# Merging with one operand in PSUM, and a projection moved into the next norm's block

## The edit

The merging keeps each row as two halves of 512 columns, one in SBUF and one in PSUM, and every max and min reads one operand from each; the sign change writes its result to PSUM. GpSimd's products of the last four units wait until the scores are written, and VectorE's first two pairs run ahead of the wait for them. Three matmuls whose result is not used follow the last unit. In the first norm VectorE multiplies the broadcast in PSUM with the centred values and writes H. The projection of attention and its addition run in the block of the second norm, in PSUM banks 4 to 7.

```diff
...
         Entry = namedtuple("Entry", "flags draw turn prepare complete made")
-        Again = namedtuple("Again", "spread take multiply taken")
+        Again = namedtuple("Again", "spread multiply taken")
         Tail = namedtuple("Tail", "flags multiply activate combine side")
...
-            g = loaded, moved, centred, squared, held, var_rdy, std_rdy, inv, spread, scaled, normed, spread2, taken, multiplied = sems(
+            g = loaded, moved, centred, squared, held, var_rdy, std_rdy, inv, spread, scaled, normed, spread2, taken = sems(
                 f"norm{'even' if int(tag[1:]) % 2 == 0 else 'odd'}",
-                "loaded moved centred squared held var_rdy std_rdy inv spread scaled normed spread2 taken multiplied")
+                "loaded moved centred squared held var_rdy std_rdy inv spread scaled normed spread2 taken")
             with ExitStack() as st:
...
-                def take_again(act, c):
-                    act.wait_ge(spread2, c + 1)
-                    act.activation(twice[:, cs(c)], again(c), ACT.Copy).then_inc(taken, 1)
-
-                def multiply_again(pool, c):
-                    pool.wait_ge(taken, c + 1)
-                    pool.wait_ge(held, c + 1)
-                    pool.tensor_tensor(twice[:, cs(c)], twice[:, cs(c)], xc[:, cs(c)], ALU.mult).then_inc(multiplied, 1)
-                again_steps = Again(spread_again, take_again, multiply_again, taken) if twice is not None else None
+                def multiply_again(dve, c):
+                    dve.wait_ge(spread2, c + 1)
+                    dve.tensor_tensor(twice[:, cs(c)], xc[:, cs(c)], again(c), ALU.mult).then_inc(taken, 1)
+                again_steps = Again(spread_again, multiply_again, taken) if twice is not None else None
                 with nc.Block() as block:
...
                             def _(pool):
-                                if twice is not None:
-                                    then.side(pool, again_steps)
-                                else:
-                                    then.side(pool)
+                                then.side(pool)
...
                     def _(act):
-                        if entry is not None:
+                        if entry is not None and entry.made is not None:
                             act.wait_ge(entry.made, 1)
...
                             act.wait_ge(armed, ARMED)
-                        if twice is not None:
-                            then.activate(act, finish, again_steps)
-                        elif then is not None:
+                        if then is not None:
                             then.activate(act, finish)
...
                         if then is not None:
-                            then.combine(dve, scale)
-                            if entry is not None:
+                            if twice is not None:
+                                then.combine(dve, scale, again_steps)
+                            else:
+                                then.combine(dve, scale)
+                            if entry is not None and entry.complete is not None:
                                 entry.complete(dve)
...
-
-        def project_add(tag, weights, sources, dst):
-            g = summed, added = sems("project", "summed added")
-            with nc.Block() as block:
-                @block.tensor
-                def _(pe):
-                    for c in range(NCH):
-                        for j, w in enumerate(weights):
-                            last = pe.matmul(bank[c], w, sources[j][:, cs(c)], start=(j == 0), stop=(j == len(weights) - 1))
-                        last.then_inc(summed, 1)
-
-                @block.vector
-                def _(dve):
-                    for c in range(NCH):
-                        dve.wait_ge(summed, c + 1)
-                        dve.tensor_tensor(dst[:, cs(c)], dst[:, cs(c)], bank[c], ALU.add).then_inc(added, 1)
-            clear(g)
...
             ARMED = 16 * (len(attention_weights(0)) + 1)
+            att = sb("A_att", [P, T], stack=st)
             for l in range(LAYERS):
...
                     V = sb("A_V", [P, NT * HEADS * DH], stack=sa)
-                    att = sb("A_att", [P, T], stack=sa)
                     V3 = V[:, :].rearrange("p (g w) -> p g w", w=DH)
...
-                        def combine(dve, scale):
+                        def combine(dve, scale, again=None):
                             def rest(n):
...
                                         scale(2 + h)
+                                    if c in (1, 2) and again is not None:
+                                        again.multiply(dve, 2 * (c - 1) + h)
                             rest(2 * NCH - 1)
-                        def side(pool, again=None):
+                        def side(pool):
                             for n in range(2 * NCH):
...
                                 pool.tensor_tensor(KL[:, h, cs(c)], kf[:, h, :], KH[:, h, cs(c)], ALU.subtract).then_inc(k_rest, 1)
-                                if 3 <= n < 3 + NCH and again is not None:
-                                    again.multiply(pool, n - 3)
-
-                        def activate(act, finish, again=None):
+
+                        def activate(act, finish):
                             finish(0)
...
                                         finish(2 + h)
-                                    if c == 1 and again is not None:
-                                        again.take(act, h)
-                                    if c == 2 and again is not None:
-                                        again.take(act, 2 + h)
                                 act.wait_ge(v_rdy, c + 1)
...
                                        (mask[:].bitcast(U16), a["c_window"].rearrange("p (v n) -> p v n", v=2))]))
-                    project_add("A3", [wo[:]], [att], H)
-
...
                         add(NCH - 1)
-                    layer_norm("n2", H, XL, g2[:, 0:1], b2n[:, 0:1],
+                    summed, = sems("project", "summed")
+
+                    def spare(sp):
+                        sp.wait_ge(summed, NCH)
+
+                    def project(pe):
+                        for c in range(NCH):
+                            pe.matmul(bank[4 + c], wo[:], att[:, cs(c)], start=True, stop=True).then_inc(summed, 1)
+
+                    def attend(dve, moved):
+                        for c in range(NCH):
+                            dve.wait_ge(summed, c + 1)
+                            dve.tensor_tensor(H[:, cs(c)], H[:, cs(c)], bank[4 + c], ALU.add).then_inc(moved, 1)
+
+                    layer_norm("n2", H, XL, g2[:, 0:1], b2n[:, 0:1], entry=Entry([summed], spare, project, attend, None, None),
                                then=Stage(g, fetch, side if l + 1 == LAYERS else None, multiply, activate, combine))
...
-            def step_views(i, low, high, next_low, next_high, c):
+            def next_bit(i):
                 p, k = half_steps[i]
-                n = half_steps[i + 1][0] // 2 if k == 1 else k // 2
+                return half_steps[i + 1][0] // 2 if k == 1 else k // 2
+
+            def step_views(k, n, mirror, low, high, next_low, next_high, c):
                 lo = low.rearrange("p (m c n) -> p m c n", c=2, n=n)[:, :, c, :]
                 hi = high.rearrange("p (m c n) -> p m c n", c=2, n=n)
-                hi = hi[:, :, 1 - c, ::-1] if k == p and k > 2 else hi[:, :, 1 - c, :] if k == p and k > 1 else hi[:, :, c, :]
+                hi = hi[:, :, c, :] if not mirror else hi[:, :, 1 - c, ::-1] if n > 1 else hi[:, :, 1 - c, :]
                 to = (next_low, next_high)[c]
...
                         unit(u)
+                    for _ in range(3):
+                        pe.matmul(bank[3], fold[:], XL[:, 0:CH], start=True, stop=True)
                     pe.wait_ge(copied, NU)
...
                         pool.wait_ge(copied, u + 1)
+                        if u == NU - AFTER:
+                            pool.wait_ge(chosen, 2)
                         pool.tensor_tensor(hall_of(u), hall_of(u), gate_of(u), ALU.mult).then_inc(joined, 1)
...
                             dve.wait_ge(compared, 4 * i + 1)
+                        p, k = half_steps[i]
                         for c in range(2):
-                            lo, hi, dlo, dhi = step_views(i, lows[i % 2], highs[i % 2], lows[1 - i % 2], highs[1 - i % 2], c)
+                            lo, hi, dlo, dhi = step_views(k, next_bit(i), k == p and k > 1, lows[i % 2], highs[i % 2], lows[1 - i % 2], highs[1 - i % 2], c)
                             dve.tensor_tensor(dlo, lo, hi, ALU.max).then_inc(compared, 1)
...
                     dve.wait_ge(compared, 4 * LAST + 3)
-                    step(dve.tensor_scalar(FAB[0:E, 0, :], runs[E:P, :], -1.0, None, ALU.mult))
-                    dve.tensor_tensor(FAB[0:E, 1, :], runs[0:E, :], FAB[0:E, 0, :], ALU.max)
-                    step(dve.tensor_tensor(FAB[E:P, 1, :], runs[0:E, :], FAB[0:E, 0, :], ALU.min))
```

(29 more changed lines are left out.)

## What the kernel has to compute

```python
# first layer, two times
xl = _ln(x, ln1_g, ln1_b)
q, k, v = xl @ wq + bq, xl @ wk + bk, xl @ wv + bv      # 2 heads of 64, rotary on q and k
att = softmax(q @ k.T / sqrt(64)) @ v
x = x + att @ wo
xl2 = _ln(x, ln2_g, ln2_b)
hid = xl2 @ w1 + b1
x = x + (hid * sigmoid(1.702 * hid)) @ w2
# around it: x + first_layer(layernorm(x))
...
# last layer: 64 experts, groups of 64 tokens, K = 16
router_scores = softmax(xt @ Wr + br)
order = argsort(-router_scores, axis=0)                 # each expert sorts all 2,048 tokens
group_score = sorted_vals.reshape(Tq, G, En).sum(axis=1)
_, top_flat = top_k(group_score.reshape(-1), Tq * K)    # the best groups are chosen
fs = where(mask, router_scores, 0.0)
fs = fs / (fs.sum(-1) + 1e-6)
out = einsum(silu(up) * gate * fs, Wdown) + fs @ bdown
```

## Where the time went without the edit

| | |
|---|---|
| time, median of 3 runs | 1230.8 us (1225.18 to 1231.56) |
| the profiled execution | 1232.77 us, span 1231.0 us |
| TensorE busy | 1087.0 us (88%) |
| VectorE busy | 851.8 us (69%) |
| ScalarE busy | 617.5 us (50%) |
| GpSimd busy | 522.7 us (42%) |

### Its profile

How to read it: one execution, slowest core, us unless ns; L and a number is a source line. 1 busy time by engine, 2 the same in 40 slices (tenths; PEclk the granted TensorE clock), 3 DMA queues, 4 the chain that set the end, 5 groups by cost and what they waited for, 6 DMA issues and landing times. The chain is left out here.

```text
span 1231.0 us, 29467 instructions
## 1 busy us (share of the span) xinstructions
PE 1087.0 (88%) x11677; PEld 699.6 (57%) x11677; DVE 851.8 (69%) x1511; ACT 617.5 (50%) x1416; POOL 522.7 (42%) x453
## 2 busy tenths in 40 slices
PE   6799899899897879998887999876998989968898
PEld 4588635688444448644446854533665444443897
DVE  5788557787457978534897733797466589998555
ACT  3566445665435669443668913401564368844100
POOL 1676302676106975312995530033343047744000
PEclk9899999999999989999998999998998999988899
DMA  3200000200002210011220000000000011100001
GB/s 83 80 1 2 10 5 18 80 2 2 1 1 60 60 31 3 2 71 34 53 60 6 3 16 14 12 5 4 4 4 3 14 24 19 21 9 1 14 28 53
DMA packets 52791, 28.08 MB, mean 23 GB/s; under 512 B 35474, under 2 KB 46268, under 8 KB 52284
## 3 DMA queue, kind: packets, MB, share of 16 engines
q1 hardware_dynamic: 52668, 26.36, 8.7%
HBM read 17.17 MB, written 1.05 MB: 15 GB/s over the span
## 5 line engine op out<-in xcount | busy, mean ns | idle before, releaser
L371 POOL TENSOR_TENSOR A_pr<-A_pr,A_rs 128x1024 f32<-128x1024 f32 x64 | 121.2, 1895 | 57.4 <-DVE A_rs L438 57.4
L475 ACT ACTIVATE A_pr<-psb,A_nm 128x1024 f32<-128x1024 f32 x64 | 71.2, 1112 | 49.5 <-DVE A_nm L432 49.2
L428 DVE TENSOR_REDUCE A_mx<-psb 128x1 f32<-128x1024 f32 x64 | 78.1, 1220 | 8.8 <-PE psb L384 4.9
L1263 POOL TENSOR_TENSOR F_raw<-F_raw,F_rc 128x1024 f32<-128x1024 f32 x32 | 75.6, 2364 | 17.5 <-DVE F_raw L1333 17.0
L2076 PE MATMUL psb<-M_wd,M_gates 128*128 128x128 f32 x512 | 69.5, 279 | 0.0
L1281 PE MATMUL psb<-F_wqkv,F_hst 128*128 128x512 f32 x128 | 64.0, 625 | 6.2 <-ACT F_hst L1344 4.5
L2012 PE MATMUL psb<-XL,M_wu 128*128 128x512 f32 x128 | 68.3, 616 | 1.2 <-ACT M_ST L2134 1.2
L2296 DVE TENSOR_TENSOR M_gates<-M_hall,psb 128x512 f32<-128x512 f32 x64 | 43.9, 688 | 35.7 <-PE psb L2071 35.7
L2015 PE MATMUL psb<-XL,M_wg 128*128 128x512 f32 x128 | 67.0, 605 | 0.0
L2076 PEld LDWEIGHTS psb<-M_wd,M_gates 128*128 128x128 f32 x512 | 63.7, 191 | 4.3 <-DVE M_gates L2296 2.5
L408 PE MATMUL psb<-A_pt,A_V 128*64 128x128 f32 x1024 | 63.0, 276 | 3.5 <-ACT A_pt L482 3.5
(11 more groups left out here) (376 smaller groups left out, 2932.2 us busy)
## 6 DMA issues: line engine op xcount, KB each, us to landing
F_VS<-F_V SPq DMA_DIRECT2D x62, 128.0 KB, 2.3
F_raw<-in_c_xpos_dram SPq DMA_DIRECT2D x3, 1024.0 KB, 4.7
F_wqkv<-in_L_ffn_wqkv_dram SPq DMA_DIRECT2D x3, 768.0 KB, 7.2
A_w<-in_L_attn_w_dram SPq DMA_DIRECT2D x4, 256.0 KB, 3.7
M_wu<-in_L_ffn_Wup_dram SPq DMA_DIRECT2D x16, 64.0 KB, 2.0
M_wg<-in_L_ffn_Wgate_dram SPq DMA_DIRECT2D x16, 64.0 KB, 2.2
M_wd<-in_L_ffn_Wdown_dram SPq DMA_DIRECT2D x16, 64.0 KB, 1.8
M_sel<-in_c_select_dram SPq DMA_DIRECT2D x16, 64.0 KB, 1.9
```

What stands on the lines that cost most here:

```text
L371: pool.tensor_tensor(p, p, rs[:, u % 2:u % 2 + 1].broadcast_to([P, SEQ]), ALU.mult).then_inc(scaled, 1)
L428: dve.tensor_reduce(mx[:, u % 2:u % 2 + 1], sview(u), AX, ALU.max).then_inc(maxed, 1)
L475: act.activation(pr[:, u % NP, :], sview(u), ACT.Exp, bias=nm[:, u % 2:u % 2 + 1], scale=scale, accum_out=su[:, u % 2:u % 2 + 1]).then_inc ...
L1263: pool.tensor_tensor(rs[:, o, :], rs[:, o, :], rc[:, o, :], ALU.add).then_inc(unit, 1)
```

## Expected

VectorE alone was taken to set the end of the merging, with TensorE bounding the last stage for 86 us. The terms 6.3 + 3.0 + 3.0 + 0.5 = 12.8 us gave 1218 us, range 1211 to 1225.

## Measured

The edit saved 1.2% of the run time.

The kernel after takes 1215.04 us (median of 4 runs, 1211.78 to 1219.19) where the kernel before takes 1231.03 us (median of 4, 1225.18 to 1231.56): ratio 0.9883, interval 0.9837 to 0.9929.

What follows compares the result with a forecast made beforehand.

Steps and rivals of the forecast that it cites:

- Merging: Sign change to first sum, 16.1 us on VectorE: one operand in PSUM gives 9.4 us, 6.7 less, of which 6.3 counted.
- its allowance: In the merging: only 6.3 of the 6.7 us counted, as TensorE must also have finished the earlier units.
- Choosing: GpSimd's last four products held back free four VectorE operations, about 3.5 us, less 0.5 at the splitting: net 3.0 us.
- what the forecast left uncounted: The three added matmuls may warm TensorE for up to 1 us more, not counted in the sum.
- the 0.5 us of the forecast: In the choosing: the held-back products meet the splitting, of which one operation is on the path, costing 0.5 us.
- Projection in the next norm's block: Attention's projection, last addition to first square, 2.4 us: centring follows directly in one block, 1.5 us less, twice, 3.0.
- First norm: VectorE gets GpSimd's four products, loses contention but waits longer for TensorE's next broadcast: 0.5 us counted.
- The way to the other side: Last stage, TensorE-bound for 86 us: a fifth at half clock costs 17 us, ending at 1235 us; chance of slower 0.04.

## Review

### Why the prediction was right

The forecast was 1218 us in a range of 1211 to 1225, from a sum of 12.8 us; measured were 1215.0 and, a second time, 1218.5 us against 1231.0 and 1229.2. The main cause is the one forecast: VectorE alone set the end of the merging, its operations with both operands in SBUF were stretched up to 2.5 times beside GpSimd's products (1.75 instead of 0.69 us), and with one operand in PSUM they are not. The merging went from 16.13 to 9.89 us. With the products beside it cut to one column, the old merging took 8.52 us and the new one 9.89 as before: GpSimd's company cost the old form 7.6 us and costs the new one nothing, and PSUM by itself saves nothing. The merging put alone into the kernel before gave 1225.15 us, ratio 0.9946 (0.9922 to 0.9970), with a merging of 9.89 us.

Point by point:

- Merging, forecast 6.3 us: a new length of 9.4 us, so 6.7 less, and 0.4 set aside in case TensorE's earlier units were not done. The new length is 9.9, mainly because four 64x512 operations follow each other at 0.71 us and not at 0.61, so the stage gave 6.24. Then 1.0 of it is lost again at once: four 64x8 copies that come after the sum moved under GpSimd's last product before the ranking and took 1.70 us instead of 0.70. Net 5.2. The forecast let the ranking follow the sum directly and set its allowance aside for TensorE, which was not the limit; the loss came from contention of the kind that it counted elsewhere.
- Choosing, forecast 3.0 us: 3.5 for four operations freed of GpSimd's company, less 0.5 for the first splitting operation, beside which the held-back products now run. The choosing gave 3.37 in the first two profiles. The collision costs more than forecast, but mostly behind the choosing: with the products held back until the splitting was done, the four splitting operations took 2.49 instead of 5.73 us, and the stretch from the first selection to the first product with the down weights 6.13 instead of 7.64, 1.5 us. That this stretch did not grow by as much fits what the forecast left uncounted, the three unused matmuls: in all seven profiles without them the granted clock was at half for 3.0 to 5.8 us of it, in none of the seven with two or three of them at all (six of the seven without them also had the old waits). The old form took 7.27 to 8.63 us there, the new form 7.64 or 7.65, and 8.82 in one profile that lacked the unused matmuls alone. Two errors, one on each side, nearly cancel here.
- The price of the choosing is not one number. It took 11.1 and 11.2 us in two profiles and 12.3 in the four others with these waits, one of them with the choosing alone changed. In those four TensorE stood longer at half clock (3.8 to 4.3 us instead of 2.5 to 2.8), so that ScalarE, which empties the units first, copied the scores about 0.5 to 0.9 us later; and GpSimd's product was then ahead of the first splitting operation, which took 1.10 to 1.34 us instead of 0.69. That is the 0.5 us of the forecast. The old form took 14.6 us in every profile, so the gain is 2.2 to 3.5 us, around the 3.0 that was forecast.
- Projection in the next norm's block, forecast 3.0 us, as the centring would follow the projection directly. It gave 1.51 us twice, 3.0. From the two traces 1.20 of the 1.51 go to the block's end and order and 0.31 to a table load of ScalarE that is now done earlier; no run separates the two.
- First norm, forecast 0.5 us: VectorE would lose GpSimd's contention and wait longer for TensorE. Measured were 1.45. The first half was right: its subtractions took up to 1.78 us under GpSimd's products and 0.69 after. The second half was wrong: VectorE's waits for TensorE fell from 4.2 to 3.7 us. Without GpSimd's products and with none on VectorE the stretch was only 0.6 us shorter still.
- The way to the other side, a fifth of the last loop at half clock, did not come: from the first product with the down weights to the last it took 74.2 to 75.0 us in every profile.

The stages sum to 13.8 us in the first two profiles, and to 12.2 to 13.5 with the choosing between its two lengths and the stretch behind it at its average. That 12.8 stands so near is in part luck: the merging was put 1.1 us too high and the first norm 0.95 too low. What the first measurement shows beyond the stages, and what the second lacks, fits TensorE's clock in the 650 to 661 us of the middle, in which nothing was changed: with the identical program up to the routing it took 661.1 us in the kernel before, 654.3 us in the one with the merging alone and 650.9 us in the one with the choosing alone. The mean granted clock of the kernel after was 0.963 to 0.972 in the four executions of the first measurement and 0.959 to 0.966 in the six of the second.

### What to carry to other kernels

A VectorE operation with two tensor operands in SBUF cost its free time here only while GpSimd was idle; beside a GpSimd product it took up to 2.6 times that (1.78 us for 0.68), so either an operand goes to PSUM where VectorE is the limit, or GpSimd waits until VectorE's path is over. Every saving moves what comes next against something else: here copies slid under a product for 1.0 us, and making one GpSimd product wait for them gave it back. A product that is held back is cheap only if its new place is free too: held until the scores were written, GpSimd's products stretched the splitting from 2.49 to 5.73 us, and held until the splitting was done, they did not. Where the runs of one program spread by 0.6%, compare stage by stage between the same instructions: a stage of 25 us repeated to 0.02 us while the whole moved by 8, and where a stage has two lengths, as the choosing had, one profile of each kernel is not enough.

### What the runs showed of the hardware that was not expected

- The same instructions took lengths up to 10 us apart: the middle's 8,202 matmuls took 570.7 us of busy time at a mean granted clock of 0.97 and 579.7 us at 0.96. The stretches at half clock fell at different places in each run.
- The sign change of 64x1024 columns, one operand, took 0.69 us from SBUF to SBUF alone, 1.33 us beside GpSimd, and 1.22 us with its result in PSUM whatever the company. The PSUM form gives up the fast rate as well as the contention. The Trainium skill (VectorE: DVE Perf Modes, section "Why PSUM operands drop a tier") says that an operation in fp32 with a PSUM operand runs at the single rate; 1.22 against 0.69 us agrees.
- Tiny operations are stretched too: a 64x8 copy took 0.17 us, and 0.42 us on average beside one GpSimd product.
- Which of the two starts first decides who pays: a splitting operation (64x512, two operands in SBUF) that started with GpSimd's product or up to 0.12 us ahead of it took 0.68 us and the product 1.70 to 1.82; one that started 0.5 to 0.7 us behind it took 1.10 to 1.34 us and the product 1.27.
- GpSimd pays as well: its product of 1.27 us took 1.69 us on average (6.74 us for four) beside VectorE's operations in before.
- A wait written ahead of an activation did not hold back its table load, which ran 3.2 us before the wait was over.
